# Another place for the context's root in the attention loop, and another cut of the router's logits and counts behind the last group

## The edit

GpSimd's step computes the context's root at its end, behind the masks of K, and no longer before the spread of the reciprocals (`spread(g * 2 - 1, 1)`). In the tail TensorE computes the first 20 tiles of logits in five pieces between the operations of the last group, and the other 44 behind its output projection. VectorE first finishes the last group and then chooses in four parts; it counts in three parts, each of which carries the sums of the part before it. The counts' tiles are laid out by part. In the routing phase the conversion of token numbers moves from VectorE to GpSimd, and the slot addition reads the three parts one by one.

```diff
-L1, L2, L3, L4 = 34, 38, TT - 2 * GP, TT - GP
+L1, L2, L3 = 20, 44, TT - GP
+COUNTED = tuple((slice(E * a, E * b), a, b) for a, b in ((0, L2), (L2, L3), (L3, TT)))
+def by_expert(a, part, first, end):
+    return a[:, part].rearrange("p (e t) -> p e t", t=end - first)
...
@@ attention phase, TensorE, after the last group's step
                 turn(last.g * 2 + 1, 1, 1)
                 pe.wait_ge(d_ready, 4 * NG * nl)
-                logits(0, 0, L1).then_inc(lg_ready, 1)
+                logits(0, 0, 4)
                 widen(last.g * 2, 0)
+                logits(0, 4, 6)
                 values(last, 1)
-                pe.wait_ge(y_ready, last.g)
+                logits(0, 6, 12)
+                widen(last.g * 2 + 1, 1)
+                logits(0, 12, 14)
+                project_out(last)
+                logits(0, 14, L1).then_inc(lg_ready, 1)
+                pe.wait_ge(y_ready, last.g + 1)
                 turn_x(last.shift(-1))
-                logits(1, L1, L2)
-                widen(last.g * 2 + 1, 1)
+                logits(1, L1, L2).then_inc(lg_ready, 1)
                 pe.wait_ge(xt_ready, last.g)
-                project_out(last)
-                logits(1, L2, L3).then_inc(lg_ready, 1)
-                pe.wait_ge(y_ready, last.g + 1)
                 turn_x(last)
-                logits(2, L3, L4)
-                logits(2, L4, TT).then_inc(lg_ready, 1)
+                logits(2, L2, L3).then_inc(lg_ready, 1)
+                logits(3, L3, TT).then_inc(lg_ready, 1)
...
@@ attention phase, VectorE, after the last group's step
+                def count(i):
+                    part, first, end = COUNTED[i]
+                    both, upto = by_expert(r.both, part, first, end), by_expert(r.upto, part, first, end)
+                    tiles = slice(first, end)
+                    linked(dve.tensor_tensor(both, r.m1[:, tiles, :].rearrange("p t e -> p e t"),
+                                             r.m2[:, tiles, :].rearrange("p t e -> p e t"), ALU.add))
+                    added = r.both
+                    if i:
+                        added = carried
+                        linked(dve.tensor_copy(carried[:, part], r.both[:, part]))
+                        linked(dve.tensor_tensor(by_expert(carried, part, first, end)[:, :, 0], both[:, :, 0],
+                                                 by_expert(r.upto, *COUNTED[i - 1])[:, :, first - COUNTED[i - 1][1] - 1],
+                                                 ALU.add))
+                    linked(dve.tensor_tensor_scan(r.upto[:, part], c.keep[:, part], added[:, part], 0.0, ALU.mult,
+                                                  ALU.add))
...
                 normalise(last, 0)
-                dve.wait_ge(p_ready, 4 * NG * nl)
-                choose(0, 0, L1)
                 recip(last.g * 2 + 1, 1)
                 normalise(last, 1)
                 residual(last)
                 if closing:
                     ln.dve_statistics(dve, last, y_ready)
                     ln.dve_moments(dve, last)
-                choose(1, L1, L3)
-                choose(2, L3, TT)
-                linked(dve.tensor_tensor(r.both[:, :, :], r.m1[:, :, :].rearrange("p t e -> p e t"),
-                                         r.m2[:, :, :].rearrange("p t e -> p e t"), ALU.add))
-                linked(dve.tensor_tensor_scan(r.upto[:, :, :].rearrange("p e t -> p (e t)"),
-                                              c.keep[:, :, :].rearrange("p e t -> p (e t)"),
-                                              r.both[:, :, :].rearrange("p e t -> p (e t)"), 0.0, ALU.mult, ALU.add))
+                dve.wait_ge(p_ready, 4 * NG * nl)
+                choose(0, 0, L1)
+                choose(1, L1, L2)
+                count(0)
+                choose(2, L2, L3)
+                count(1)
+                choose(3, L3, TT)
+                count(2)
...
@@ attention phase, GpSimd, every group's step
                     if closing and a.shift(-2).exists():
                         gain(a.shift(-2))
-                    if a.layer == 0 and beyond(a.place, 1):
-                        context.pool_rstd(pool, a.shift(-2))
-                    elif a.unrolled and NG <= a.g < NG + 2:
-                        context.pool_rstd(pool, At(nl, a.g - 2))
                     if prior:
                         spread(g * 2 - 1, 1)
                     add_bias(a)
                     if a.shift(2).exists():
                         mask_k(a.shift(2), 0)
+                    if a.layer == 0 and beyond(a.place, 1):
+                        context.pool_rstd(pool, a.shift(-2))
+                    elif a.unrolled and NG <= a.g < NG + 2:
+                        context.pool_rstd(pool, At(nl, a.g - 2))
...
                 spread(last.g * 2, 0)
                 if closing:
                     ln.pool_rstd(pool, last.shift(-1))
-                    gain(last.shift(-1))
                 spread(last.g * 2 + 1, 1)
                 if closing:
+                    gain(last.shift(-1))
                     ln.pool_rstd(pool, last)
                     gain(last)
...
@@ routing phase, VectorE
-                dve.wait_ge(made, 2)
-                linked(dve.tensor_copy(tok2[:, :], toki[:, :, :].rearrange("p c t -> p (c t)")))
...
-                linked(dve.tensor_tensor(w["slot"][:, :, :], ps_rank[:, :, :].rearrange("p e t -> p t e"),
-                                         ce["base"][:, None, :].broadcast_to([P, TT, E]), ALU.add))
+                for part, first, end in COUNTED:
+                    ins = dve.tensor_tensor(w["slot"][:, first:end, :],
+                                            by_expert(ps_rank, part, first, end).rearrange("p e t -> p t e"),
+                                            ce["base"][:, None, :].broadcast_to([P, end - first, E]), ALU.add)
+                linked(ins)
...
@@ routing phase, GpSimd
+                pool.wait_ge(made, 2)
+                pool.tensor_copy(tok2[:, :], toki[:, :, :].rearrange("p c t -> p (c t)")).then_inc(tok_ready, 1)
```

More of the change, by code:

```diff
@@ L242, in load_constants @@
     c.ones = n.sb("ones", [P, P])
-    c.keep = n.sb("keep", [P, E, TT])
+    c.keep = n.sb("keep", [P, E * TT])
     c.numi = n.sb("numi", [P, NT], I32)
@@ L295, in _ @@
             pool.memset(c.tri[:, :], 0.0)
-            pool.memset(c.keep[:, :, :], 1.0).then_inc(made, 1)
+            pool.memset(c.keep[:, :], 1.0).then_inc(made, 1)
             pool.wait_ge(made, 8)
-            pool.memset(c.keep[:, :, 0:1], 0.0)
+            for part, first, end in COUNTED:
+                pool.memset(by_expert(c.keep, part, first, end)[:, :, 0:1], 0.0)
             pool.affine_select(out=c.tri[:, :], in_=c.tri[:, :], compare_op=ALU.is_gt, fill=-1.0, base=0,
@@ L466, in attention_phase @@
         context = Context(n, c, r)
-        ps_l = [ps_s[:, i].rearrange("p a b -> p (a b)") for i in range(3)]
+        ps_l = [ps_s[:, i].rearrange("p a b -> p (a b)") for i in range(4)]
         lg_ready, chosen = n.sem("lg_ready"), n.sem("chosen")
         v_key = n.sb("v_key", [P, TT])
+        carried = n.sb("carried", [P, E * TT])
         eq, key, rest = (dd[:, i // 2].rearrange("p r b s -> p (r b s)")[:, i % 2 * TT * E:(i % 2 + 1) * TT * E].rearrange(
@@ L1974, in route_phase @@
         n = Names(nc, ctx, tag)
-        ps_rank = n.ps("ps_rank", [P, E, TT])
+        ps_rank = n.ps("ps_rank", [P, E * TT])
         ps_tot = n.ps("ps_tot", [P, E])
@@ L2000, in route_phase @@
                                                        n.sem("weight_ready"))
+        tok_ready = n.sem("tok_ready")
         sum_half, p2_ready = n.sem("sum_half"), n.sem("p2_ready")
@@ L2031, in _ @@
             def _(pe):
-                def flat(a):
-                    return a[:, :, :].rearrange("p e t -> p (e t)")
-                pe.matmul(ps_tot[:, :], c.ones[:, :], r.upto[:, :, TT - 1], start=True, stop=True).then_inc(
+                pe.matmul(ps_tot[:, :], c.ones[:, :], by_expert(r.upto, *COUNTED[2])[:, :, TT - L3 - 1], start=True, stop=True).then_inc(
                     tot_ready, 1)
-                pe.matmul(flat(ps_rank), c.tri[:, :], flat(r.both), start=True, stop=False)
-                pe.matmul(flat(ps_rank), c.ones[:, :], flat(r.upto), start=False, stop=True).then_inc(rank_ready, 1)
+                pe.matmul(ps_rank[:, :], c.tri[:, :], r.both[:, :], start=True, stop=False)
+                pe.matmul(ps_rank[:, :], c.ones[:, :], r.upto[:, :], start=False, stop=True).then_inc(rank_ready, 1)
                 def hot(b, s):
@@ L2058, in _ @@
                 act.activation(v["e2"][:, :], v["d2"][:, :], ACT.Exp).then_inc(ex_ready, 1)
+                act.wait_ge(tok_ready, 1)
                 def hot(b, s):
@@ L2390, in build @@
             r.top1, r.top2 = m.sb("top1", [P, TT]), m.sb("top2", [P, TT])
-            r.both, r.upto = m.sb("both", [P, E, TT]), m.sb("upto", [P, E, TT])
+            r.both, r.upto = m.sb("both", [P, E * TT]), m.sb("upto", [P, E * TT])
```

## The computation

```python
def _L0(x, encoder_output, ...):           # 128 sequences of 64 tokens, D = 128, 16 heads of 8
    x = _layernorm(x + _attn(x, x, x, ..., True), ln1_g, ln1_b)                   # causal
    x = _layernorm(x + _attn(x, encoder_output, encoder_output, ..., False), ln2_g, ln2_b)
    return _layernorm(x + _moe(x, router_w, router_b, e_w1, e_b1, e_w2, e_b2), ln3_g, ln3_b)

def _moe(x, rw, rb, w1, b1, w2, b2):       # 8192 tokens, E = 8 experts, K = 2
    router_weights = jax.nn.softmax(xf @ rw + rb, axis=-1)
    topw, topi = jax.lax.top_k(router_weights, K)
    topw = jax.nn.softmax(topw, axis=-1)
    ...

def _L1(query, key, value, ...):           # key and value are the context
    qn, kn, vn = (_layer_norm(a, ln1_g, ln1_b) for a in (query, key, value))
    x = query + _attn(qn, kn, vn, ...)
    return x + gelu(_layer_norm(x, ln2_g, ln2_b) @ w1 + b1) @ w2 + b2

x = _L0(x, ctx_1024, ...)
x = _L1(x, ctx_1024, ctx_1024, ...)
```

## Baseline

| | before |
|---|---|
| time, median of 3 runs | 1462.14 us (1458.33 to 1463.03) |
| profiled execution: its own time, its span | 1464.14 us, 1462.0 us |
| TensorE busy | 1264.9 us (87%) |
| ScalarE busy | 1000.5 us (68%) |
| VectorE busy | 951.1 us (65%) |
| GpSimd busy | 902.4 us (62%) |
| mean granted TensorE clock | 0.946 |

### One profiled run, no edit

One profiled execution on the slowest core, in us unless ns is written; L12 is line 12 of the kernel. 1 busy time (PEld: TensorE's weight loads), 2 busy tenths in 40 slices (PEclk: granted clock), 3 DMA queues, 4 the chain that ended last, 5 costly groups with the idle time before them and its releaser, 6 DMA issues. The chain is left out here.

```text
span 1462.0 us, 60488 instructions
## 1 busy us (share of the span) xinstructions
PE 1264.9 (87%) x23142; PEld 1057.5 (72%) x23142; DVE 951.1 (65%) x2133; ACT 1000.5 (68%) x2080; POOL 902.4 (62%) x1429
## 2 busy tenths in 40 slices
PE   4999999989999999696999999905888888898997
PEld 2777777767888788586999999903666666676775
DVE  3877777777878874693555555425788788873332
ACT  1777777767887884195787788605777778885553
POOL 2577766666776773206999998566666677423331
PEclk9999999999999998597999999955999999999999
DMA  3233333323222220221222232222222322121221
GB/s 119 76 115 101 100 107 114 104 81 90 80 85 86 79 68 22 80 58 38 87 82 81 80 89 77 73 74 58 71 75 74 86 69 84 54 65 46 72 72 43
DMA packets 140280, 113.90 MB, mean 78 GB/s; under 512 B 17184, under 2 KB 113952, under 8 KB 140192
## 3 DMA queue, kind: packets, MB, share of 16 engines
q1 hardware_dynamic: 131744, 95.42, 22.1%
q0 software_dynamic: 8448, 17.32, 4.7%
HBM read 78.55 MB, written 34.08 MB: 77 GB/s over the span
## 5 line engine op out<-in xcount | busy, mean ns | idle before, releaser
L847 DVE TENSOR_REDUCE at_mx<-at_ps_s 128x16 f32<-128x1024 f32 x128 | 156.1, 1220 | 91.8 <-PE at_ps_s L578 45.9
L780 ACT ACTIVATE at_pt<-at_ps_t 128x1024 f32<-128x1024 f32 x128 | 130.7, 1021 | 69.9 <-PE at_ps_t L592 69.1
L773 ACT ACTIVATE at_pr<-at_dd 128x1024 f32<-128x1024 f32 x128 | 135.2, 1056 | 34.8 <-DVE at_dd L855 34.8
L2303 ACT ACTIVATE ex_hg<-ex_ps_h,ex_wt 128x128 f32<-128x128 f32 x544 | 155.0, 377 | 1.2 <-PE ex_ps_y L2264 1.2
L2341 DVE COPY ex_wt<-experts 128x1156 f32 x136 | 105.1, 773 | 77.6 <-issue 62.0
L855 DVE TENSOR_TENSOR at_dd<-at_ps_s,at_mx 128x1024 f32<-128x1024 f32 x128 | 153.7, 1202 | 0.1
L2235 POOL DMA_INDIRECT ex_xg<-x,ex_ti x136 | 135.7, 998 | 24.5 <-issue 22.9
L2255 PE MATMUL ex_ps_h<-ex_xt,ex_wt 128*128 128x128 f32 x1088 | 149.3, 281 | 0.9 <-ACT ex_xt L2295 0.9
L1906 POOL DMA_INDIRECT l_yg<-rows,l_sl x128 | 125.4, 980 | 31.8 <-issue 30.2
L2264 PE MATMUL ex_ps_y<-ex_wt,ex_hg 128*128 128x128 f32 x1088 | 144.5, 276 | 0.4 <-ACT ex_hg L2303 0.4
L592 PE MATMUL at_ps_t<-ident,at_pr 128*128 128x128 f32 x1024 | 139.9, 280 | 5.3 <-ACT at_pr L773 3.4
(11 more groups left out here) (247 smaller groups left out, 3221.9 us busy)
## 6 DMA issues: line engine op xcount, KB each, us to landing
rows<-ex_y SPq DMA_DIRECT2D x136, 64.0 KB
x<-at_ln_out SPq DMA_DIRECT2D x32, 256.0 KB, 3.1
at_kx<-in_xt SPq DMA_DIRECT2D x16, 256.0 KB, 2.8
at_qx<-in_xt SPq DMA_DIRECT2D x16, 256.0 KB, 2.7
at_vin<-in_xt SPq DMA_DIRECT2D x16, 256.0 KB, 2.8
at_xr<-in_x SPq DMA_DIRECT2D x16, 256.0 KB, 3.0
cx<-in_ctx SPq DMA_DIRECT2D x16, 256.0 KB, 3.2
x1t<-at_xt SPq DMA_DIRECT2D x16, 256.0 KB, 3.4
```

The source lines that it names most:

```text
L773: act.activation(pr[:, p], dd[:, p], ACT.Exp, scale=SCALE).then_inc(p_ready, 1)
L780: act.activation(pt[:, 2 * h + p], ps_t[:, :, :, :], ACT.Copy).then_inc(pt_ready, 1)
L847: dve.tensor_reduce(mx[:, p], ps_s[:, :, 4 * p:4 * p + 4, :], AX.X, ALU.max).then_inc(mx_ready, 1)
L2303: ins = act.activation(hg[:, s % 2, f, :], ps_h[s % HB][:, f, :], ACT.Gelu, bias=wt[:, s % HB, B1 + f:B1 + f + 1])
```

## Measured

Change in run time: -1.5%.

| | before | after |
|---|---|---|
| time, median of 10 runs | 1462.36 us (1457.45 to 1474.63) | 1440.72 us (1435.65 to 1449.35) |
| ratio after to before | | 0.9851, 95% interval 0.9817 to 0.9885 |
| profiled execution: its own time, its span | 1464.14 us, 1462.0 us | 1453.73 us, 1451.8 us |

The kernel is faster by 1.49%: 0.0149 x 1462.36 is 21.8 us, with 16.8 to 26.8 us by the interval.

The account below looks back on a forecast made before the run. The prediction took TensorE to set the pace in layer 0's attention, its largest wait being for GpSimd's spread reciprocals. It summed 11.7 + 2.4 - 0.3, about 14 us, to 1448 us, range 1442 to 1455 us.

Parts of the forecast that it names:

- The main cause: Layer 0, attention: GpSimd's five context operations before the spread make TensorE wait, 14.1 us in 13 waits.
- The root was said to disturb nobody in its new place: GpSimd, layer 0: behind the K mask it idles 4.30 us, so the moved 1.9 us should delay nobody.
- The first term: Root's move in layer 0: 11 to 12 of the 14.1 us reach the end, 11.7 us in the sum.
- The tail was to bring 2.4 us: Layer 1's tail: logits in small pieces and choice and count in parts save 2.4 us.
- finishing the last group 12 us sooner: Layer 1's tail: small pieces of logits let the last group and its LayerNorm finish about 12 us earlier.
- its bound of 3 us on TensorE's end: Layer 1's tail: TensorE, with only some 3.5 us of waits, ends about 3 us earlier at most.
- the smaller last count: VectorE, end of the tail: the last count shrinks from 2.3 us, while more small operations come ahead of the end.
- Routing was to cost 0.3 us: Routing phase: the index copy leaving VectorE is hidden behind rank matmuls; three slot additions cost 0.3 us.
- The way to be slower: Late root and interleaved logits hit next spread and TensorE clock; tail grows some 5 us, 1467 us; slower: chance 0.02.

## Afterwards

### Why the prediction was right in kind and too small in size

**The main cause.** In layer 0, TensorE waited once a group for the reciprocals that GpSimd spreads over the heads, since GpSimd first computed the context's root, five small operations of 1.9 us in all. Moving the root behind the masks of K shortened ten middle groups from 17.62 to 16.25 us each. With the root moved alone the kernel took 1438.6 us against 1458.7 us, ratio 0.9861, against 0.9851 for the whole change; with all of the change except that move it took 1459.6 us, ratio 1.0000. The forecast named this cause, and it holds: the wait of 14.1 us is gone, and GpSimd's idle time of 4.30 us behind the K mask took in the moved work.

**The root was said to disturb nobody in its new place.** Right. A further operation of 1.02 us there left the groups at 16.25 us; in the old place it made them 19.04 us instead of 17.62.

**The first term was mis-sized: 11 to 12 of 14.1 us "reach the end".** This is the step that failed. The sum took 11.7 us for the root's move; the tail of the attention phase began 19.6 us earlier, and with the root moved alone 20.1 us earlier, with a time 20.3 us shorter. Three things were off:

- The forecast took off about a sixth, because the rest would turn up at another wait. It didn't: TensorE's other waits in layer 0 sum to 9.7 us before and 10.1 us after, and the groups of the loop became shorter by the whole of their wait.
- The wait was read from TensorE's matmuls. The gap before the matmul was 1.19 us at 251.08 and 1.08 us at 268.64, while the weight loads before the same matmuls stood idle for 1.40 and 1.29 us, and these two groups became 1.44 and 1.29 us shorter. The waits view of the weight loads in the kernel before has

```profile
PEld at_ps_o L620 <- issue: 17.0, 14, 1.7
```

  17.0 us in the same stretch, where the matmuls have 14.1. Over the ten middle groups the gaps before the matmuls sum to 11.4 us and those before the weight loads to 13.5 us, and the groups became 13.7 us shorter. The page of the Trainium skill titled "Perfetto Trace Analysis" says, under "Tensor Engine Instruction (MATMUL, LD_WEIGHTS)", that a TensorE instruction's end is computed from its size and not observed. That holds for both kinds of row, so the figures show which gap priced this wait, and why the matmuls' gap is too short stays open.
- The 17.0 us leave 2.6 of the 19.6 us, most of which lie at the change of layers. From the residual addition of group 12 to that of group 16 the 73.8 us before became 69.1 us, 4.7 us less; the weight loads' waits for the spread reciprocals are 2.4 us of this. TensorE's gaps that the profile puts down to issue sum to 6.3 us there before and 5.5 us after. And the kernel before has a granted clock of 0.50 for some 3 us behind one of them, where the changed kernel's profile has no such drop. What a drop is worth is seen with the root moved alone: one group has the same gap of 1.80 us as in the changed kernel, but the clock fell behind it, and the group took 19.98 us instead of 17.92 us, of which another gap explains 0.4 us. So the drop cost some 1.6 us. Such drops stand in some profiles and not in others: the four groups took 66.0 to 70.4 us in the four profiles without the root in front of the spread, and 73.6 and 73.8 us in the two with it as before. So this part of the gain is not a sure one; no run took it apart.

**The tail was to bring 2.4 us.** The last group was to finish sooner between smaller pieces of logits, and TensorE with it. It brought none: 42.85 us from the first logits to the last count became 42.95 us, and the kernel with all but the root's move has ratio 1.0000. This second error had the other sign and hid a part of the first: without the 2.4 us the forecast would have been about 11 us. The forecast was right that finishing the last group 12 us sooner would not carry through, and its bound of 3 us on TensorE's end was right too: the last logits end 35.7 us after the first, instead of 37.3 us. What it mis-sized is what follows on VectorE. The 5.5 us from the last logits to the last count became 7.2 us; they are 5.5 us in all three profiles of the old tail with the root's power operation done once, and 7.2 us in all three of the new tail. With the operation doubled in front of the spread they are 8.7 us, where TensorE's last logits end already 32.2 us after the first. In the new tail VectorE was now the engine behind: it idled for 6.14 us before the second part's logits and then worked from 575.32 to 591.72 us with one gap of 1.16 us, through three parts of choosing and three of counting, so the smaller last count no longer followed the last logits at once. TensorE also lost 2.19 us to a gap inside the last group's value products that the profile puts down to issue. With all but the root's move it was 1.91 us in the same place, with the power operation doubled behind the K mask only 0.21 us, and the kernel before has none there. In that third profile the new tail took 41.3 us, but the old tail with the root moved alone took 41.4 us, so the gap alone doesn't decide. These are readings of the traces; no run took the gap or VectorE's chain apart.

**Routing was to cost 0.3 us.** From the last count, through the row numbers, to the first product that gathers the token numbers (`rt_ps_tok`) it is 11.64 us before and 11.83 us after, 0.2 us more.

**The sum.** 11.7 + 2.4 - 0.3 gave 14 us. Measured in the two traces, the terms are 19.6 - 0.1 - 0.2, about 19 us, within the 16.8 to 26.8 us that the runs' interval allows.

**The way to be slower** that was named, a root that runs into the next spread and a lower TensorE clock in the tail, didn't happen: GpSimd still idled for 2.95 us before that spread, and from the first logits to the last the granted clock was 0.57 before and 0.61 after.

### What to carry to other kernels

Where the limiting engine waits for one short tile of a helper engine in every round of a loop, look at what that helper does directly before the tile; work that nobody needs in this round belongs behind it, in front of the helper's longest idle time. Here such a wait came off in full, in every round; expect that where the other engines are themselves waiting for the limiting one, and price it also by the gap before the weight load. A large wait in code that runs once, such as the 14.17 us of VectorE in this tail, says little: first ask how much idle time the engine that sets the end has there, and which engine comes next: here VectorE gave back what TensorE gained.

### What the runs showed of the hardware that was not expected

- A longer wait of TensorE can cost more than itself. With GpSimd's spread later by one more microsecond, TensorE's wait of 2.15 us was followed by some 3 us at a granted clock of 0.51, and eight transposes took 1.91 instead of 1.04 us; the groups grew by 1.42 us for 1.02 us of added work. Not each such wait was followed by a drop: of the seven waits of 2.14 us and more in layer 0, four were and three weren't, the longest of 2.37 us among these. The waits of up to 1.2 us in the loop of the kernel before show no drop: the granted clock was 1.00 from 90 to 300 us. The page "TensorE: Matmul & The Clock Gate" of the Trainium skill, in "Part 1: The HAM clock gate", has two levels, 1.2 and 2.4 GHz; the trace agrees, with 0.51 and 1.00 of full speed in neighbouring stretches.
- The same gap can be followed by a drop in one execution and not in another. At the change of layers a gap of 1.80 us left the clock at 1.00 in the changed kernel and was followed by 0.50 for some 3 us with the root moved alone; the group took 17.92 and 19.98 us, 0.4 us of the difference being another gap.
- TensorE's clock fell while it was busy with the router's logits, which have 8 columns for each weight load. In the tail before it went from 1.00 to 0.50 about 2 us into the first 12.81 us of logits, without any idle time there. The logits' pace fell with it. The windows view of their line alone shows it; behind the stretch stand PE's and PEld's busy times with instruction counts, the granted clock, the DMA share and GB/s:

```profile
568.40:569.40 1.00, 1.00 (x11) 1.00 (x11) 1.00 0.05 16
573.40:579.40 6.00, 6.00 (x30) 6.00 (x29) 0.50 0.15 44
```

  That is 11 matmuls a microsecond at the higher level and 5 at the lower one. After the change the first 4 tiles took 0.96 us at a granted clock of 1.00, and the 24 tiles of the longest piece 10.25 us at 0.50: 0.24 and 0.43 us a tile.
